# Load slots for taps and tables in dead u, and the GLU stage's raw weights loaded in the convolution

## What was changed

Once batch 0's part of u has been used by its outputs, five slots, each for the taps and the tables of one pair, are laid over it, and later five more over batch 1's part. The taps and tables of batch 1's outputs use the first five, those of batches 2 and 3 all ten; the tables of a pair come with one transfer. From batch 1 on, the 3 old taps slots serve as further slots for y, so that there are 5. The raw GLU, output and gate weights are loaded into batch 2's part of u during the last outputs phase, one transfer a pair from its sixth pair on. The GLU stage then loads no weights, and splits the GLU weights ahead of its first GELU; its buffers are laid out in another order, and the clearing of `own_x1` comes behind the first GELUs.

```diff
+        FLAT = u.rearrange("p k c -> p (k c)")
+        s.raw = FLAT[:, 2 * BG * Q * CH:3 * BG * Q * CH]
+        TAPS, TABLES = P * PAIR * Q, PAIR * 2 * P
+        DEEP = BG * Q * CH // (TAPS + TABLES)
+        PER_PAIR = PAIR * Q * CH
...
+        def slot_of(n):
+
+            if n < PAIRS:
+                return n % TR
+            return TR + ((n - PAIRS) % DEEP if n < 2 * PAIRS else (n - 2 * PAIRS + DEEP) % (2 * DEEP))
+
+        def y_slot_of(k):
+
+            return k % YS if k < PAIRS // 2 else (k - PAIRS // 2) % (YS + TR)
...
+        def pairs_until_free(n):
+
+            last = [m for m in range(n) if slot_of(m) == slot_of(n)]
+            d = slot_of(n) - TR
+            covered = -(-(deep_base(d) + TAPS + TABLES) // PER_PAIR) if d >= 0 else 0
+            return max(covered, last[-1] + 1 if last else 0)
...
-                    if n >= TR:
-                        sp.wait_ge(out_used, (n - TR + 1) * PAIR)
+                    if pairs_until_free(n):
+                        sp.wait_ge(out_used, pairs_until_free(n) * PAIR)
...
+                def load_tables(n):
+
+                    d = slot_of(n) - TR
+                    sp.dma_start(deep_tables[d], s.powers[n * PAIR:(n + 1) * PAIR].rearrange("g p m j -> p g m j")
+                                 ).then_inc(tables_loaded[d], 16)
+
+                def load_next_weights(i):
+
+                    if i == 0:
+                        sp.wait_ge(out_used, 3 * PAIRS * PAIR)
+                    if i < KD:
+                        to, of = s.raw[:, i * 2 * D:(i + 1) * 2 * D], glu_WT[i * P:(i + 1) * P, :]
...
                 for b_in, b_out in PHASES:
                     for i in range(PAIRS):
+                        if b_out == NBATCH - 1 and 5 <= i < 5 + KD + 2:
+                            load_next_weights(i - 5)
                         if b_out is not None:
                             n = b_out * PAIRS + i
                             load_taps(n)
-                            for g in range(n * PAIR, (n + 1) * PAIR):
-                                load_out(g)
+                            if n >= PAIRS:
+                                load_tables(n)
+                            else:
+                                for g in range(n * PAIR, (n + 1) * PAIR):
+                                    load_out(g)
                         if b_in is not None:
                             load_in(b_in * PAIRS + i)
+                sp.wait_ge(next_weights_loaded, 16 * (KD + 2))
...
-                for k in range(KD):
-                    sp.dma_start(glu_stage[:, k], glu_WT[k * P:(k + 1) * P, :]).then_inc(glu_w_loaded[k], 16)
-                for loaded, stage, W in zip(w_loaded, stages, (out_WT, gate_w1T)):
-                    sp.dma_start(stage, W.rearrange("(k p) n -> p k n", p=P)).then_inc(loaded, 16)
...
+                for k in range(KD):
+                    nc.scalar.activation(gw_hi[:, k], glu_stage[:, k], ACT.Copy).then_inc(w_hi, 1)
                 for b in BLOCKS:
...
-                        for k in range(KD):
-                            act.wait_ge(glu_w_loaded[k], 16)
-                            nc.scalar.activation(gw_hi[:, k], glu_stage[:, k], ACT.Copy).then_inc(w_hi, 1)
-                        for loaded, stage, (hi, _lo) in zip(w_loaded, stages, split_to):
-                            act.wait_ge(loaded, 16)
+                        for stage, (hi, _lo) in zip(stages, split_to):
                             nc.scalar.activation(hi[:, :, :], stage, ACT.Copy).then_inc(w_hi, 1)
```

More of the change, by code:

```diff
@@ L669, in project_and_powers, with convolve @@
         nc.all_engine_barrier()
-def convolve(nc, s, u, scan_same, scan_cross, tap_weights, skip):
+def convolve(nc, s, u, scan_same, scan_cross, tap_weights, skip, glu_WT, out_WT, gate_w1T):
     with ExitStack() as ctx:
@@ L691, in convolve, with deep_base, uses_before @@
         first_taps = sb("first_taps", [P, QUADS, P])
+        FLAT = u.rearrange("p k c -> p (k c)")
[3 more added lines that the diff above has]
+        PER_PAIR = PAIR * Q * CH
+        def deep_base(d):
+            return d // DEEP * BG * Q * CH + d % DEEP * (TAPS + TABLES)
+        deep_taps = [FLAT[:, deep_base(d):deep_base(d) + TAPS].rearrange("p (j c) -> p j c", j=P) for d in range(2 * DEEP)]
+        deep_tables = [FLAT[:, deep_base(d) + TAPS:deep_base(d) + TAPS + TABLES].rearrange("p (g m j) -> p g m j", g=PAIR, m=2)
+                       for d in range(2 * DEEP)]
+        def slot_of(n):
[4 more added lines that the diff above has]
+            return k % YS if k < PAIRS // 2 else (k - PAIRS // 2) % (YS + TR)
+        def uses_before(n, of):
+            return sum(of(m) == of(n) for m in range(n))
+        def pairs_until_free(n):
[3 more added lines that the diff above has]
+            return max(covered, last[-1] + 1 if last else 0)
         zeros = y_s[0:G // PAIR, 0].rearrange("p j i t -> p (j i t)")
@@ L703, in convolve @@
         pg_out_loaded = [sem(f"pg_out_loaded{i}") for i in range(OR)]
-        taps_loaded = [sem(f"taps_loaded{i}") for i in range(TR)]
+        taps_loaded = [sem(f"taps_loaded{i}") for i in range(TR + 2 * DEEP)]
+        tables_loaded = [sem(f"tables_loaded{i}") for i in range(2 * DEEP)]
         taps_cleared, cleared = sem("taps_cleared"), sem("cleared")
@@ L711, in convolve @@
         scan_op = sem("scan_op")
+        next_weights_loaded = sem("next_weights_loaded")
         out_used, y_kept = sem("out_used"), sem("y_kept")
-        y_saved = [sem(f"y_saved{i}") for i in range(YS)]
+        y_saved = [sem(f"y_saved{i}") for i in range(YS + TR)]
+        y_slots = [y_s[:, i] for i in range(YS)] + [
+            taps[:, i].rearrange("p j c -> p (j c)").rearrange("p (k i t) -> p k i t", k=2 * PAIR, i=2) for i in range(TR)]
+        taps_slots = [taps[:, i] for i in range(TR)] + deep_taps
         PHASES = [(0, None), (1, None), (2, 0), (3, 1), (None, 2), (None, 3)]
@@ L742, in load_taps @@
                         sp.wait_ge(zeros_saved, 16 * COPIES)
-                    if n >= TR:
-                        sp.wait_ge(out_used, (n - TR + 1) * PAIR)
+                    if pairs_until_free(n):
+                        sp.wait_ge(out_used, pairs_until_free(n) * PAIR)
                     of, rows = s.kernel[0, n], P // COPIES
-                    sp.dma_start(taps[:, n % TR].rearrange("p j c -> p (j c)"),
+                    sp.dma_start(taps_slots[slot_of(n)].rearrange("p j c -> p (j c)"),
                                  bass.AP(of.tensor, of.offset, [[PER_COPY + rows * PAIR * Q, COPIES], [PAIR * Q, rows],
-                                                                [1, P * PAIR * Q]])).then_inc(taps_loaded[n % TR], 16)
+                                                                [1, P * PAIR * Q]])).then_inc(taps_loaded[slot_of(n)], 16)
                 def load_out(g):
@@ L755, in load_out @@
                     sp.dma_start(pg_out[:, g % OR], s.powers[g]).then_inc(pg_out_loaded[g % OR], 16)
+                def load_tables(n):
[8 more added lines that the diff above has]
+                    else:
+                        at = (2 * KD + (KD, 0)[i - KD]) * D
+                        to = s.raw[:, at:at + KD * D].rearrange("p (k n) -> p k n", k=KD)
+                        of = (out_WT, gate_w1T)[i - KD].rearrange("(k p) n -> p k n", p=P)
+                    sp.dma_start(to, of).then_inc(next_weights_loaded, 16)
                 for b_in, b_out in PHASES:
                     for i in range(PAIRS):
+                        if b_out == NBATCH - 1 and 5 <= i < 5 + KD + 2:
+                            load_next_weights(i - 5)
                         if b_out is not None:
@@ L836, in give_out @@
                         r, k = g % OR, n % 2 * PAIR + j
-                        pe.wait_ge(taps_loaded[n % TR], 16 * (n // TR) + 16)
+                        pe.wait_ge(taps_loaded[slot_of(n)], 16 * uses_before(n, slot_of) + 16)
                         for pair in range(2):
@@ L841, in give_out @@
                                 nc.tensor.matmul(yp[CH * h:CH * h + CH, slot, pair, k], u[:, g * Q + q, :],
-                                                 taps[:, n % TR, :, j * Q + q], start=True, stop=False, skip_group_check=True)
-                        pe.wait_ge(pg_out_loaded[r], 16 * (g // OR) + 16)
+                                                 taps_slots[slot_of(n)][:, :, j * Q + q], start=True, stop=False, skip_group_check=True)
+                        if n >= PAIRS:
+                            pe.wait_ge(tables_loaded[slot_of(n) - TR], 16 * uses_before(n, slot_of) + 16)
+                            table = deep_tables[slot_of(n) - TR][:, j]
+                        else:
+                            pe.wait_ge(pg_out_loaded[r], 16 * (g // OR) + 16)
+                            table = pg_out[:, r]
                         if j == 0 and n % PAIRS == 0:
@@ L852, in give_out @@
                                 last = nc.tensor.matmul(yp[CH * h:CH * h + CH, slot, pair, k],
```

(45 more changed lines are left out.)

## The computation

```python
# per channel, Lseq = 8192
K = exp(dtA[:, :, None] * arange(Lseq))
k = 2.0 * einsum('hn,hnl->hl', Ceff, K).real
y = irfft(rfft(u, n=2*Lseq) * rfft(k, n=2*Lseq))[..., :Lseq] + u * D_skip[:, None]
y = gelu(y)
z = einsum('oh,bhl->bol', glu_W, y) + glu_b[None, :, None]
a, g = split(z, 2, axis=1)
out = swapaxes(a * sigmoid(g), 1, 2) @ out_W.T + out_b      # then + x, layernorm, + x
...
h = relu(x2 @ gate_w1.T + gate_b1)                          # gate of the experts
```

## Baseline

| what | us |
|---|---|
| time, median of 3 | 1943.56 |
| profiled execution, device time | 1945.87 |
| its span on the slowest core | 1944.0 |
| TensorE busy in the span | 1572.5 |
| VectorE busy in the span | 1313.9 |
| GELU of a y tile (ScalarE, L1234), mean | 0.624 |
| its high part (ScalarE, L1239), mean | 0.631 |
| its low part (VectorE, L1358), mean | 0.783 |
| high part of a quarter of the GLU weights (ScalarE, L1254), mean | 1.056 |
| low part of that quarter (VectorE, L1379), mean | 1.225 |

### Profiler output for the unedited kernel

One profiled execution on the slowest core, in us unless ns is written; L12 is line 12 of the kernel. 1 busy time (PEld: TensorE's weight loads), 2 busy tenths in 40 slices (PEclk: granted clock), 3 DMA queues, 4 the chain that ended last, 5 costly groups with the idle time before them and its releaser, 6 DMA issues. The chain is left out here.

```text
span 1944.0 us, 30967 instructions; the slowest of 8 cores (1918.7 to 1944.0 us)
## 1 busy us (share of the span) xinstructions
PE 1572.5 (81%) x11205; PEld 1198.9 (62%) x11205; DVE 1313.9 (68%) x3265; ACT 694.5 (36%) x1348; POOL 519.9 (27%) x649
## 2 busy tenths in 40 slices
PE   3998666565888877677999999999999994387787
PEld 2776555353555544356777777777777773265665
DVE  4888999089647370047677666776777663999994
ACT  5997554341222201152333333333333321123212
POOL 1324445200000000004344434444444441122213
PEclk9999888796888888888999999999999997598989
DMA  3223444664878777688444444444444402799991
GB/s 88 73 75 98 126 129 109 163 159 104 218 205 216 200 210 213 197 221 210 130 130 130 130 130 130 130 131 135 137 138 132 125 13 67 240 308 305 309 325 54
DMA packets 193520, 308.39 MB, mean 159 GB/s; under 512 B 22032, under 2 KB 102672, under 8 KB 193368
## 3 DMA queue, kind: packets, MB, share of 16 engines
q1 hardware_dynamic: 139168, 266.64, 46.4%
q10 hardware_dynamic: 53240, 35.59, 6.5%
q0 software_dynamic: 960, 4.18, 0.8%
HBM read 268.36 MB, written 106.94 MB: 193 GB/s over the span
## 5 line engine op out<-in xcount | busy, mean ns | idle before, releaser
L1416 POOL TENSOR_TENSOR rstdc<-varc,minus_half 128x1 f32<-128x1 f32 x192 | 153.1, 798 | 875.5 <-DVE varc L1280 875.5
L71 PE MATMUL zp<-g_hi,gw_hi 128*128 128x512 f32 x512 | 208.0, 406 | 25.0 <-DVE gw_lo L1379 21.3
L71 PE MATMUL zp<-g_hi,gw_lo 128*128 128x512 f32 x512 | 203.9, 398 | 0.0
L71 PE MATMUL zp<-g_lo,gw_hi 128*128 128x512 f32 x512 | 203.7, 398 | 0.0
L841 PE MATMUL yp<-taps,u 128*64 128x128 f32 x1024 | 146.1, 418 | 36.9 <-DMA taps<-kernel_d 36.8
L1760 DVE SCALAR_TENSOR_TENSOR mixed<-expert,gate,mixed 128x1024 f32<-128x1024 f32 x112 | 165.1, 1474 | 7.5 <-DMA expert<-tw_d 0.5
L984 DVE TENSOR_TENSOR scan_a<-scan_same,states 128x64 f32<-128x64 f32 x248 | 67.0, 270 | 141.6 <-ACT states L898 133.2
L1225 ACT ACTIVATE hp<-hp,gate_bias 128x512 f32<-128x512 f32 x64 | 42.4, 662 | 254.5 <-PE hp L71 254.5
L71 PEld LDWEIGHTS zp<-g_hi,gw_hi 128*128 128x128 f32 x512 | 97.7, 191 | 46.8 <-DVE gw_lo L1379 21.6
L841 PEld LDWEIGHTS yp<-taps,u 128*64 128x64 f32 x1024 | 75.7, 163 | 73.4 <-issue 36.4
L852 PE MATMUL yp<-pg_out,states 32*64 32x128 f32 x2048 | 100.2, 318 | 23.2 <-DVE states L991 22.9
(11 more groups left out here) (265 smaller groups left out, 3946.5 us busy)
## 6 DMA issues: line engine op xcount, KB each, us to landing
expert<-tw_d SPq DMA_DIRECT2D x128, 512.0 KB, 6.0
taps<-kernel_d SPq DMA_DIRECT2D x64, 512.0 KB
tw_d<-in_TW1T SPq DMA_DIRECT2D x64, 512.0 KB, 6.0
tw_d<-in_TW2T SPq DMA_DIRECT2D x64, 512.0 KB, 7.3
pg_in<-powers_d SPq DMA_DIRECT2D x64, 256.0 KB, 5.5
pg_out<-powers_d SPq DMA_DIRECT2D x128, 128.0 KB, 9.6
y_d<-y_s ACTq DMA_DIRECT2D x32, 512.0 KB, 15.4
y_t<-y_d SPq DMA_DIRECT2D x64, 256.0 KB, 7.4
```

Of the source, the lines that this page charges most:

```text
L71: done = nc.tensor.matmul(out_, a, b, start=(first and k == 0 and m == 0), stop=(last and k == pairs - 1 and m == 2))
L1416: nc.gpsimd.tensor_tensor(rstdc[:, which, i], varc[:, which, i], s.minus_half[:, :], ALU.pow).then_inc(root[which], 1)
```

## Expected

The prediction took transferred bytes and VectorE's last scan as floors of the last 32 pairs; 23 us there plus 7 us at the GLU's start made 30 us, 1943.5 - 30 = 1913.5 us, forecast as 1914 us, range 1898 to 1931 us.

## Timing with the edit

New time over old: 0.9961, so close to no change.

The change makes the kernel 0.4% faster: 1931.89 us as the median of 9 runs against 1940.63 us for the kernel before, ratio 0.9961 with a 95% interval of 0.9946 to 0.9976. The ratio counts only the fast runs of each, without those in which one half of the chip showed a lower granted clock and took longer. By it the gain is about 7.6 us, a quarter of the forecast.

A forecast was written before the change was run, and what follows sets the result against it.

The forecast's parts named there:

- the rate of the transfers in the outputs phases: Convolution's last 32 pairs: 33.5 MB plus 4.2 MB of weights at 250 GB/s end near 795 us, a gain of 23 us.
- The wait for taps would go: Last 32 pairs: ten load slots instead of three remove most of PE's 30.5 us wait for taps.
- ScalarE's wait for a y slot: Last 32 pairs: five y slots instead of two remove most of the 74.8 us ScalarE waits for a saved slot.
- The floor of the scan: Last 16 pairs can't end before VectorE's last scan allows: 722 + 16 x 3.5 = 778 us plus the last y save.
- The GLU's start: PE's 21.3 us wait for gw_lo shrinks to about 14 us, a gain of 7 us.
- Everything behind moves up unchanged: All work behind the GLU's start keeps its length and only begins earlier.
- The way to a slower kernel that the prediction named: DMA engines near their limit: weights lengthen outputs by 18 us, eat the 7 us; about 1954 us; over 2% slower: 0.03.

## Looking back

### Why the prediction was wrong

About 30 us were forecast, 1914 us with a range of 1898 to 1931 us, and 1931.89 us were measured. Two steps failed, and they partly cancel. That the direction came out right, and the range was missed by only a microsecond, is luck: the gain came from a stage that the forecast left unchanged.

*The step that failed: the rate of the transfers in the outputs phases.* These are the last two phases of the convolution, in which each pair loads taps and tables and saves y. The forecast counted 33.5 MB plus 4.2 MB of weights, 4 MB of them fetched ahead, at an estimated 250 GB/s, a rate that no row of this stretch showed, and so let the GLU stage begin at 797 us instead of 820 us, 23 us earlier. The core moved 226 GB/s from 660 to 800 us; at that rate the same 33.7 MB take 149 us from 657 us, to about 806 us, and the outputs ended at 811.9 us, against 807.0 us before (means over the cores). The 820 us were those of the slowest core: VectorE's first instruction of the GLU stage comes some 5 us behind the last outputs matmul, at 812.3 us before and 817.3 us after as means over the cores.

The rate before was 203 to 224 GB/s, and more slots did not lift it: with the ten load slots and five y slots alone, and the weights loaded late as before, it was 226 and 212 GB/s in the two windows from 720 to 800 us. Waiting for a free slot was indeed mostly removed: SyncE, which issues the loads, waited 41.3 and 30.7 us for tables and taps slots from 690 to 800 us, and 11.1 us after the change. But the transfers then took longer: a y save of 512 KB took 17.4 us to land before, in the median from 700 to 800 us, and 24 to 28 us with the new slots alone. Leaving out most of the table loads, a quarter of the bytes, cut two pairs from 8.9 to 6.6 us, so the transfers, not the slots, set the pace, and the 4.2 MB came on top. The timeline shows where: the copies of y (one for two pairs) of the changed kernel are 8.1 us ahead of before at the 26th (745.2 against 753.3 us) and 4.9 us behind at the 32nd and last (812.3 against 807.4 us). From the 26th to the 30th two pairs take 12.8 us, and 8.9 us with the new slots alone. SyncE issues the six transfers of weights between 726 and 773 us in line with the loads of taps, and TensorE's waits for taps grow to 4.9 us each, at a DMA share of 0.84.

*The wait for taps would go.* It stayed, 33.9 against 30.5 us. The new slots alone cut it to 19 to 24 us, from 25 to 31 us on the eight cores; the weights put it back. ScalarE's wait for a y slot did go; no run had the y slots alone, so what they bring was not shown.

*The floor of the scan.* The forecast was right that VectorE's last scan would not hold back the outputs: the last 16 pairs ended long after 722 + 16 x 3.5 us. With fewer tables loaded the outputs ended at 775.8 us, and there too TensorE did not wait for the scan.

*The GLU's start.* A wait of TensorE 7 us shorter was forecast, 14 instead of 21.3 us, for a y load and four GELUs with their splits. It was 17.8 us, and the gap from the last outputs matmul to the first GLU matmul fell by 5.5 us (23.6 to 18.1 us). The mechanism was right and the remainder mis-sized: the change puts the split of the GLU weights ahead of the first GELU, 3.90 us on ScalarE that the forecast did not count there, with 1.28 us for a load of its function table behind it.

*Everything behind moves up unchanged.* This step failed to the other side. The GLU stage fell from 736.2 to 724.9 us although its products are the same and TensorE's granted clock is 1.00 in both. The cause is where the operands lie: g, v and x2 (the GELU's output, the GLU's output and the input of the gate) are multiplied with the weights gw, ow and gt. The change moves g, v and x2 by an odd number of 128-byte steps and the weights by an even number or not at all, so that both operands of each product start at the same place modulo 256, and back-to-back matmuls start every 227.4 instead of 232.9 ns. An unused buffer of 128 bytes a partition put into the kernel before, and nothing else, gives 1927.6 us against 1940.85 us (ratio 0.9935).

The main cause of the measured outcome is therefore this: the 0.4% come from the operands' addresses, worth some 13 us alone, and not from the loads. The loads as a whole take part of it back: the new slots alone gain 5 us, and bringing the weights forward costs 8.6 us, with the shorter gap counted (measured with the old slots and the new order of buffers). The three add up to -13 - 5 + 8.6, about -9 us, and the change measured -7.6 us.

The way to a slower kernel that the prediction named, weights that only lengthen the outputs, is what happened to the loads; the price it gave, 18 us, compares with 14 to 15 us measured (811.9 against 798.3 us with the new slots, 818.9 against 803.5 us with the old ones). Its reason, that the DMA engines were near what eight cores can get, was not shown: in the final feed-forward the eight cores move 300 to 318 GB/s each.

### What to carry to other kernels

Moving a transfer forward into a stage is free only if that stage's transfers are not already what TensorE waits for; more slots bring little there (5 us here), and taking bytes away is the test that tells. When a change reorders buffers, look at a stage it should not touch: a shift of its mean matmul by a few ns, at the same granted clock, is worth checking against the operands' addresses with a padding of one small buffer. A gain that a patch shows is not evidence for the mechanism it was written for.

### What the hardware showed that was not expected

A 128x512 matmul of this kernel's GLU stage, at a granted clock of 1.00, starts 5.5 ns (2.4%) later after the last when its two operands start 128 bytes apart modulo 256, 232.9 against 227.4 ns; tried at 32 and 160 modulo 256 only. The Trainium skill, "TensorE: Matmul & The Clock Gate", section "Step-by-step: what each phase is for", says that TensorE has two independent SBUF read ports, so that loading the next weights does not steal read bandwidth from the running matmul. Here the spacing depends on the operands' relative address, and the measurement decides; that the two reads get in each other's way is a reading of it that no run shows. By what part of the memory this comes was not tried.
